# Attention in the transformer layers: V as the weight of the product, scores divided before they are transposed

## What was changed

The row sums come from ScalarE's accumulator during the exponentials, VectorE inverts them, and GpSimd divides the exponentials in place before TensorE transposes them. The product with V has V as the stationary operand (64 columns for one head) and the transposed probabilities as the moving one; the two heads of a unit write the upper and lower 64 partitions of one bank, so the output comes out transposed and `turn_o` is gone. The high and low parts are taken per unit. The lags grow by one round and the later steps of stream 0 move by one or two rounds.

```diff
-    OT_AT, WO_AT, LATE_AT, NORM_AT, NT_AT = 12, 13, 15, 16, 18
+    WO_AT, LATE_AT, NORM_AT, NT_AT = 14, 16, 18, 20
-    TLAG, PLAG, VLAG, RB, TR, TB = 2, 2, 4, 4, 3, 2
+    TLAG, PLAG, VLAG, RB, TR, TB = 2, 3, 5, 4, 3, 2
-        V = [R.sb(f"v{s}", [NT, LH, V1]) for s in two]
+        V = [R.sb(f"v{s}", [NT, LH, LD]) for s in two]
...  GpSimd, after the keys and ahead of both streams' bias additions
+                        for u in range(U):
+                            hold(pool, K.pool_passed, *rd.at(t, u + 1))
+                            for c in range(NT):
+                                own = slice(1 if ATTN_UNITS[u][1] == 0 and c % 2 == 0 else 0, 2)
+                                x = SM[u % RB][:, c, own, :]
+                                ins = nc.gpsimd.tensor_scalar(x, x, rden[u % RB][:, c:c + 1], None, ALU.mult)
+                            ins.then_inc(*shares.up())
...  VectorE
+                        def low_oT(u):
+                            (pair, g, s), name = ATTN_UNITS[u], ("o", u)
+                            part = slice(g * 2 * P, (g + 1) * 2 * P)
+                            v.wait_ge(*o_high.at(t, u + 1))
+                            nc.vector.tensor_tensor(OTL[s][:, pair, part], ring.bank(name)[:, 0:2 * P], plain(OT[s][:, pair, part]), ALU.subtract).then_inc(*ring.out(name))
+                        def invert_sums(u):
+                            v.wait_ge(*probs.at(t, u + 1))
+                            nc.vector.reciprocal(rden[u % RB][:], den[u % RB][:]).then_inc(*rd.up())
...  VectorE's round: maximum of k, copy of k - PLAG, then
+                            if k < U:
+                                invert_sums(k)
                             if k >= VLAG:
-                                (reciprocal of the sums and division of the output)
+                                low_oT(k - VLAG)
...  ScalarE's round
-                                    ins = nc.scalar.activation(x, x, ACT.Exp, bias=nmax[k % RB][:, c:c + 1], scale=-1.0)
+                                    ins = nc.scalar.activation(x, x, ACT.Exp, bias=nmax[k % RB][:, c:c + 1], scale=-1.0, accum_out=den[k % RB][:, c:c + 1])
...  (copy of k - PLAG), then
-                            if k == OT_AT:
-                                high_oT(0)
+                            if k >= VLAG:
+                                high_oT(k - VLAG)
...  TensorE's round
-                                pe.wait_ge(*probs.at(t, u + 1))
+                                pe.wait_ge(*shares.at(t, u + 1))
...
-                                for c in range(NT):
-                                    w, h = 2 * g + c % 2, 2 * pair + c // 2
-                                    for a in range(1 if w == 0 else 0, 2):
-                                        mm = nc.tensor.matmul(bank[:, c * V1:(c + 1) * V1], PT[u % TR][:, c, a, :], V[s][:, w - 1 + a, h, :],
-                                                              start=(a == 0 or w == 0), stop=(a == 1))
+                                w = 2 * g
+                                blocks = [(w, 1, 0, 2)] + ([(w - 1, 0, 0, 1)] if w else []) + [(w + 1, 3, 1, 2)]
+                                for n, (j, at, first, last) in enumerate(blocks):
+                                    for b in range(2):
+                                        part = PT[u % TR][:, 2 * b:2 * b + 2].rearrange("p w a j -> p (w a j)")[:, at * P:(at + last - first) * P]
+                                        mm = nc.tensor.matmul(bank[b * LD:(b + 1) * LD, first * P:last * P], V[s][:, j, 2 * pair + b, :], part,
+                                                              start=(n == 0), stop=(n == len(blocks) - 1))
-                            if k == OT_AT:
-                                turn_o(0)
...
-                        turn_o(1)
```

More of the change, by code:

```diff
@@ L1293, in layer_phase @@
     TURN_AT = {1: len(TILE_UNITS) - 2, 2: len(TILE_UNITS) - 1}
-    OT_AT, WO_AT, LATE_AT, NORM_AT, NT_AT = 12, 13, 15, 16, 18
+    WO_AT, LATE_AT, NORM_AT, NT_AT = 14, 16, 18, 20
     HIDDEN_PARTS = (0,), (1,), (2, 3), (4, 5)
-    U, V1 = len(ATTN_UNITS), LD + 1
-    TLAG, PLAG, VLAG, RB, TR, TB = 2, 2, 4, 4, 3, 2
+    U = len(ATTN_UNITS)
+    TLAG, PLAG, VLAG, RB, TR, TB = 2, 3, 5, 4, 3, 2
     with R.stack:
@@ L1320, in layer_phase @@
         SM, PT = ([R.sb(f"{n}{i}", [NT, 2, P]) for i in range(c)] for n, c in (("scores", RB), ("probsT", TR)))
-        nmax, rden = ([R.sb(f"{n}{i}", [NT]) for i in range(RB)] for n in ("nmax", "rden"))
+        nmax, den, rden = ([R.sb(f"{n}{i}", [NT]) for i in range(RB)] for n in ("nmax", "den", "rden"))
         halves = [R.sb(f"halves{s}", [NT, 2, 6]) for s in two]
@@ L1356, in layer_phase @@
         groups = []
-        oT_groups = lambda s: [(("oT", s, k), "V") for k in range(PAIRS_H)]
         wo_groups = lambda s: [(("wo", s, g), "V") for g in range(NT // 2)]
@@ L1373, in layer_phase @@
                 groups += [(("o", k - VLAG), "V")]
-            if k == OT_AT:
-                groups += oT_groups(0)
             if k == WO_AT:
@@ L1381, in layer_phase @@
                 groups += nT_groups(0)
-        groups += oT_groups(1)
         groups += hidden_groups(0, HIDDEN_PARTS[0]) + wo_groups(1)
@@ L1400, in layer_phase @@
         h_high = Sig(R.sem("hT_high"), STREAMS * KD, STREAMS * KD)
-        o_high = Sig(R.sem("oT_high"), STREAMS * PAIRS_H)
+        o_high = Sig(R.sem("oT_high"), U)
         n_high, n_low = Sig(R.sem("nT_high"), STREAMS * KD), Sig(R.sem("nT_low"), STREAMS * KD)
@@ L1415, in layer_phase @@
         rd = Sig(R.sem("sums_inverted"), U)
+        shares = Sig(R.sem("probs_divided"), U)
         stat = Sig(R.sem("stats_ready"), STREAMS * NT)
@@ L1471, in _ @@
                 for s in two:
-                    nc.gpsimd.memset(V[s][:, :, :, LD:V1], 1.0).then_inc(vones, 1)
                     nc.gpsimd.memset(plain(HT[s][:, 1, 0:1]), 0.0).then_inc(vones, 1)
@@ L1525, in _ @@
                             nc.gpsimd.tensor_tensor(rstd[s][:], vare[s][:], K.half[:, 0:NT], ALU.pow).then_inc(*rs.up())
-                        for x in (pstep, k_ready, roped, yb2, rs):
+                        for x in (pstep, k_ready, roped, shares, yb2, rs):
                             x.close()
@@ L1662, in _ @@
                                 nc.vector.tensor_copy(flat3(PT[(k - PLAG) % TR])[:, 4 * P + first:8 * P], ring.bank(name)[:, first:4 * P]).then_inc(*ring.out(name))
+                            if k < U:
+                                invert_sums(k)
                             if k >= VLAG:
[L1664 to L1673, removed]
+                                low_oT(k - VLAG)
                             if k == 0:
                                 scale_queries(M8 - 1)
-                            if k == OT_AT:
-                                low_oT(0)
                             if k == WO_AT:
@@ L1686, in _ @@
                         low_nT(0)
-                        low_oT(1)
                         def hidden_low(n):
@@ L1743, in _ @@
                 nc.scalar.activation(tg[:], gb[:], ACT.Tanh).then_inc(tgs, 1)
-                act.wait_ge(vones, 3 * STREAMS)
+                act.wait_ge(vones, 2 * STREAMS)
                 credit(act, ring.emptied["S"], *stored)
@@ L1774, in turned_heads, with high_oT @@
                                                      ring.bank(name)[:].rearrange("p (h j) -> p h j", h=PAIRS_H), ACT.Copy).then_inc(*ring.out(name))
[L1776 to L1779, removed]
+                        def high_oT(u):
+                            pair, g, s = ATTN_UNITS[u]
+                            act.wait_ge(*ring.ready(t, ("o", u)))
+                            nc.scalar.activation(OT[s][:, pair, g * 2 * P:(g + 1) * 2 * P], ring.bank(("o", u))[:, 0:2 * P], ACT.Copy).then_inc(*o_high.up())
                         def high_nT(s):
@@ L1800, in _ @@
                         roots(M8 - 1)
-                        for k in range(U + PLAG):
+                        for k in range(U + VLAG):
                             if k < U:
@@ L1811, in _ @@
                                 turned_heads(TURN_AT[k])
-                            if k >= PLAG:
+                            if PLAG <= k < U + PLAG:
                                 name = ("pT", k - PLAG, 0)
@@ L1816, in _ @@
                                 nc.scalar.activation(flat3(PT[(k - PLAG) % TR])[:, first:4 * P], ring.bank(name)[:, first:4 * P], ACT.Copy).then_inc(*ring.out(name))
-                            if k == OT_AT:
-                                high_oT(0)
+                            if k >= VLAG:
+                                high_oT(k - VLAG)
                         high_nT(0)
-                        high_oT(1)
                         def hidden_high(n):
@@ L1855, in _ @@
                 pe.wait_ge(consts, 4)
-                pe.wait_ge(vones, 3 * STREAMS)
+                pe.wait_ge(vones, 2 * STREAMS)
                 def turn_y(t, fresh):
@@ L1882, in turn_heads @@
```

(2 more changed lines are left out.)

## What the kernel has to compute

```python
def local_attention(q, k, v):              # a window sees itself and the one before
    ...
    sim = jnp.einsum('bhwid,bhwjd->bhwij', bq, bk)
    ...
    attn = jax.nn.softmax(sim, axis=-1)
    out = jnp.einsum('bhwij,bhwjd->bhwid', attn, bv)
    return out.reshape(b, h, n, d)

def _layer(x, wqkv, qs, ksc, wo, lg, lb, w1, b1, w2, b2):
    ...
    o = local_attention(q, k, v)
    o = o.transpose(0, 2, 1, 3).reshape(b, n, INNER)
    x = x + o @ wo
    ...                                     # shift, normalization, gated feed-forward
```

## The kernel as it stood

| | |
|---|---|
| time, median of 3 | 2299.33 us (2298.8 to 2308.28) |
| profiled execution | 2298.52 us, span 2296.8 us |
| busy in the span | PE 1852.5 us (81%), DVE 1449.0 us (63%), ACT 801.4 us (35%), POOL 544.1 us (24%) |
| one turn, projections (1365 to 1407 us) | PE 36.70 us of 42, granted clock 0.99 |
| one turn, attention, first half (1407 to 1440 us) | PE 32.00 us of 33, DVE 22.57, ACT 22.28, POOL 0.00; granted clock 0.91 |
| one turn, attention, second half (1440 to 1475 us) | PE 33.64 us of 35, DVE 25.61, ACT 14.42, POOL 3.63; granted clock 1.00 |

### Its profile

One profiled execution on the slowest core, in us unless ns is written; L12 is line 12 of the kernel. 1 busy time (PEld: TensorE's weight loads), 2 busy tenths in 40 slices (PEclk: granted clock), 3 DMA queues, 4 the chain that ended last, 5 costly groups with the idle time before them and its releaser, 6 DMA issues.

```text
span 2296.8 us, 37683 instructions
## 1 busy us (share of the span) xinstructions
PE 1852.5 (81%) x11528; PEld 1553.6 (68%) x11528; DVE 1449.0 (63%) x4249; ACT 801.4 (35%) x1635; POOL 544.1 (24%) x481
## 2 busy tenths in 40 slices
PE   7587855026647489999999999978999999999998
PEld 6565645025435369778877877866887787787796
DVE  3378875873116687577568658648656765764864
ACT  2132301001101154346346336425534533632642
POOL 1023221303742260041032113115004112211410
PEclk7588875556778799999999999998999999999999
DMA  6265512103554500010010010040001001001001
GB/s 220 100 178 141 143 63 93 38 0 88 103 110 143 168 28 5 15 39 20 19 39 20 19 39 20 11 133 1 19 19 39 20 19 39 20 19 39 20 11 47
DMA packets 127211, 132.46 MB, mean 58 GB/s; under 512 B 33068, under 2 KB 117760, under 8 KB 125984
## 3 DMA queue, kind: packets, MB, share of 16 engines
q1 hardware_dynamic: 84768, 79.35, 11.5%
q10 hardware_dynamic: 36096, 42.08, 5.3%
q0 software_dynamic: 6144, 8.52, 2.3%
HBM read 82.51 MB, written 47.42 MB: 57 GB/s over the span
## 4 chain that ended last, share of the span: by engine, by line
PE 51%; DVE 8%; issue 4%; ACT 2%; POOL 1%; ACTq 0%; DVEq 0%; POOLq 0%
PE layer_bank L124 11%; PE layer_bank L125 10%; PE layer_bank L126 10%; PE layer_bank L1991 6%; PE layer_bank L1966 4%; PE layer_bank L1980 4%; PE layer_bank L1881 2%; PE layer_bank L1889 1%; DVE layer_ss L1594 1%; DVE layer_scores L1562 1%; PE layer_bank L1907 1%; DVE layer_scores L1563 1%; DVE layer_along_t L1561 1%; DVE layer_o L1628 1%; DVE layer_scores L1636 0%
## 5 line engine op out<-in xcount | busy, mean ns | idle before, releaser
L1808 ACT ACTIVATE layer_scores<-layer_scores,layer_nmax 128x256 f32<-128x256 f32 (+1 forms) x512 | 204.6, 471 | 173.5 <-DVE layer_nmax L1654 173.5
L1513 POOL TENSOR_TENSOR layer_along_t<-layer_along_t,layer_scores 128x1024 f32<-128x1024 f32 x64 | 174.0, 2718 | 376.5 <-DVE layer_scores L1563 372.0
L1991 PE MATMUL layer_bank<-layer_v,layer_probsT 128*128 128x65 f32 x1792 | 213.4, 271 | 0.0
L1991 PEld LDWEIGHTS layer_bank<-layer_v,layer_probsT 128*128 128x128 f32 x1792 | 209.5, 192 | 0.0
L1654 DVE CUSTOM_DVE_ANT_0 layer_scores<-layer_bank,layer_mask 128x256 f32<-128x256 f32 (+1 forms) x512 | 169.4, 387 | 52.6 <-PE layer_bank L1966 51.4
L124 PE MATMUL layer_bank<-layer_wqkv_high,layer_hT 128*128 128x512 f32 x384 | 158.4, 413 | 32.9 <-DVE layer_wqkv_low_r L1548 24.4
L1521 POOL TENSOR_TENSOR layer_o<-layer_y,layer_b 128x1024 f32<-128x1024 f32 x16 | 38.2, 2386 | 535.7 <-DVE layer_y L1608 535.7
L1837 ACT ACTIVATE layer_scores<-layer_bank,layer_b_g 128x512 f32<-128x512 f32 x96 | 66.0, 688 | 266.1 <-PE layer_bank L126 266.0
L126 PE MATMUL layer_bank<-layer_wqkv_high,layer_oT 128*128 128x512 f32 x384 | 154.0, 401 | 0.0
L125 PE MATMUL layer_bank<-layer_wqkv_low_r,layer_hT 128*128 128x512 f32 x384 | 153.5, 400 | 0.0
L124 PE MATMUL layer_bank<-layer_hT,layer_w_high 128*128 128x512 f32 (+1 forms) x384 | 152.9, 398 | 0.0
(11 more groups left out here) (301 smaller groups left out, 4406.8 us busy)
## 6 DMA issues: line engine op xcount, KB each, us to landing
layer_y<-y SPq DMA_DIRECT2D x18, 512.0 KB, 4.1
mlstm_m<-running_max SPq DMA_DIRECT2D x8, 1024.0 KB, 9.2
layer_along_t<-x SPq DMA_DIRECT2D x16, 512.0 KB, 4.4
y<-layer_o ACTq DMA_DIRECT2D x16, 512.0 KB, 3.7
out<-layer_along_t ACTq DMA_DIRECT2D x16, 512.0 KB, 5.5
expert_rows<-router_row ACTq DMA_DIRECT2D x8, 528.0 KB, 4.6
nrm_ctx<-ctx SPq DMA_DIRECT2D x8, 512.0 KB, 7.3
nrm_x<-x SPq DMA_DIRECT2D x8, 512.0 KB, 7.2
```

The source lines that it names most:

```text
L1513: nc.gpsimd.tensor_tensor(T1[i][:], T1[i][:], T2[i], ALU.add).then_inc(*roped.up())
L1808: ins = nc.scalar.activation(x, x, ACT.Exp, bias=nmax[k % RB][:, c:c + 1], scale=-1.0)
L1991: mm = nc.tensor.matmul(bank[:, c * V1:(c + 1) * V1], PT[u % TR][:, c, a, :], V[s][:, w - 1 + a, h, :], start=(a == 0 or w == 0), stop=(a ...
```

## Forecast, written ahead of the run

TensorE bound the loop before (6.7 us a pair), a VectorE-ScalarE ring after (7.35 us). Per turn +3.6, +3 and +5 us against 3.8 and 2 us: net +6, eight turns +48 us, 2345 us (range 2280 to 2410).

## Timing with the edit

The edit cost 2.4% of the run time.

The changed kernel takes 2359.22 us (median of four runs, 2355.73 to 2362.38) against 2302.76 us for the kernel before, measured beside it (four runs here; the three in the table above gave 2299.33). The ratio is 1.0243 with a 95% interval of 1.0211 to 1.0275: slower by 56.5 us.

What follows compares the result with a forecast made beforehand.

Steps and rivals of the forecast that it cites:

- That TensorE's gain would not reach the end: Attention loop: cheaper V products and vanished transposes on TensorE would not shorten the time, as VectorE and ScalarE wait in a ring.
- The length of the round: ScalarE and VectorE in the attention loop: 3.9 us for a full unit, about 0.45 us less with two short blocks.
- The copy's term: ScalarE's transposed copy within a full unit's round of the attention loop: 0.57 us of the 3.9 us.
- The reads of the row sums: Reading four row sums out of ScalarE in the attention loop, priced by no row: perhaps 3 us more.
- GpSimd's division: GpSimd's divisions in the attention loop: estimated at 0.6 us a block, 2.4 us a unit, fitting under a round.
- The end of the loop: After the last units: stream 0's normalization and the first hidden product after it come about 5 us later.
- the vanished transposes of stream 1: TensorE: one of two vanished rounds of transposing finished heads, 1.9 us each, 3.8 us a turn together.
- the bias addition behind sixteen divisions: GpSimd: stream 0's bias addition of 2.39 us queues behind all sixteen units, delaying its normalization by about 5 us.
- Two microseconds of output projection hidden in TensorE's slack: Output projection on TensorE: about 2 us a turn saved by fitting into that engine's new slack.
- The loop's sum: Attention loop, per turn: +3.6 us for rounds, perhaps +3 us for reads, against vanished transposes and about 2 us of projection.

## Afterwards

### Why the prediction was right, and where its terms were off

**The main cause.** The kernel became slower because the change put ScalarE and VectorE into a closed round, whose length took TensorE's place as the pace of the attention loop: VectorE, which works in order, waits in each round for the exponentials of that round (to invert their sums) and for the high part that ScalarE takes after them, and only then makes the next maxima, for which the next exponentials wait. Two units took 6.77 us on TensorE before and take 7.55 us in this round. With the work unchanged and only these two waits of VectorE moved one round later, the pace fell to 6.55 us and the time from 2359.22 to 2332.53 us (1.0243 and 1.0125 of the kernel before, measured beside each); with the row sums left out, which shortens the round, to 2316.22 us. Moving the wait for the high part alone took the pace to 6.82 us but not the time (2356.41 us), since its bank came free later and the end of the loop grew by 1.7 us; moving the other wait alone was not run. With GpSimd's division left out the pace stayed at 7.55 us, so the engine with the highest busy share wasn't the cause. The closed round is not the whole of it: with both waits moved the kernel was still 1.25% slower than the kernel before (interval 0.94 to 1.57%), because GpSimd's division then set the pace and because more is lost behind the loop. In the balance of the 7.6 us that a turn grew by, the loop has 2.7 us and what follows it 4.8 us: 3.2 us in its end, where the normalization comes late and TensorE idles, and 1.6 us in the feed-forward part, whose first products start at the lower clock.

**That TensorE's gain would not reach the end** was right. It is real: with the two waits moved and the division left out, the loop ran at 5.74 us for two units, 7.3 us a turn under the kernel before, and the whole took 2283.25 us (measured once). The closed round, with GpSimd's division as the floor behind it, gave back 10.0 us a turn in the loop (61.1 against 51.1 us).

**The length of the round** was forecast as 3.9 us for a full unit without the reads of the sums, and it was 3.90 us with them. The equal numbers are luck. The terms were read as durations of single instructions, but consecutive instructions of one engine overlap: the copy of 0.47 us lets the next begin after 0.37 us, the low part of 0.42 us after 0.34 us. The copy's term, 0.57 us, was that of 512 columns, too: with the lag of three rounds a full unit's round copies the 384 columns of a short unit. With the reads left out the full round measured 3.52 us. With the reads the forecast came to about 7.9 us for two units; 7.55 us were measured.

**The reads of the row sums**, given as perhaps 3 us a turn with no row to price them, cost more: each read shows 0.19 us in the trace and adds 0.09 to 0.10 us, four in a unit, and leaving them out saved 4.4 us from the first scores to the last and 43 us in all, 5.4 us a turn.

**GpSimd's division** was said to fit under a round at 0.6 us a block. It does, but barely: a block of 256 columns takes 0.92 us, the eight blocks of two units (two of them of 128 columns) 6.6 us, against 7.55 us. The estimate took the time for a column from an addition of 1024 columns, another operation and shape. The consequence was missed: once the round is opened, GpSimd is the next floor, at 6.55 us, only 0.2 us under the pace of the kernel before.

**The end of the loop** was given 5 us more and 1.9 us less for the vanished transposes of stream 1, and grew by 3.2 us (1.6 and 1.6), which fits. The reason given, the bias addition behind sixteen divisions, was only part of it: with it moved ahead of the last division the normalization's factor came 1.5 us earlier after the last scores, of the 2.6 us it had been late, and the end of the loop was 1.3 us shorter. With the division left out the end was 2.2 us shorter. Where the last microsecond comes from is not shown.

**Two microseconds of output projection hidden in TensorE's slack** was wrong. From the scores of unit 14 to those of unit 15, 9.7 us pass with the projection in between, a round of 3.8 us and all of the projection's 5.8 us. VectorE needed the scores that stood behind the projection in TensorE's order, and nothing had been made ahead. The loop's sum was met all the same: 3.6 us for the round, 3 us for the reads, less 1.9 us for one round of transposes and these 2 us, make +2.7 us a turn, and +2.7 us were measured. That is luck: the pace was forecast to slow by about 2 us a turn more than it did, and this term was 2 us too good.

**The clock** wasn't in the sum. After TensorE's idle time of 3.27 us at the end of the loop the granted clock was 0.50, the lower of its two levels, and the first twelve hidden products started over 4.43 us instead of 2.88. That is 1.6 us a turn, some 13 us in all, of the size by which the forecast (2345 us) fell short; the other errors of the sum nearly cancelled, as said above.

### What to carry to other kernels

When work moves from the engine that sets the pace to others, write down for each of them, in program order, what it waits for within one round; if the waits of two in-order engines lead back to each other in the same round, the sum of that circle is the new pace, though neither is busy all the time. Take that sum from the distances of starts, not from durations. Then look for the next floor before opening the circle: here it lay only 1 us lower, and with the longer end it kept the change from paying.

### What the runs showed of the hardware that was not expected

Two products whose stationary operands have 64 columns each, with different moving data, ran side by side: in the changed kernel the instructions of the two heads start in pairs, and the pair at 1459.80 us spans 0.44 us where each of the two lasts 0.43 us. In the steady rounds the twelve instructions of a full unit (1024 columns of moving data for the two heads, float32) started over 1.02 us, where the sixteen that loaded 128 columns of probabilities each needed 1.83 us (1438.05 to 1439.88 us before). The Trainium skill's page TensorEngine Tiling (Array Packing), section Performance Considerations, recommends this exchange of the two operands when the moving side has 64 columns or fewer (here 64 of V and the column of ones); the trace agrees for TensorE's part. The same page of the Trainium skill, subsection PSUM Bottleneck, says that after a fourfold speedup the copying out of PSUM may become the limit, and to use both ScalarE and VectorE for it. Here both were used, the products became 1.8 times as fast, and the limit that came, 7.55 us for two units, lay on these two engines, but by their order rather than by their busy time (22.59 and 19.05 of 30.90 us).

GpSimd's multiplication by one value per partition took 0.92 us for 256 columns, 3.6 ns a column, more per column than its multiplication of two operands of 512 columns (1.045 us, 2.0 ns). ScalarE's accumulator is read by an instruction of its own, 0.09 to 0.10 us of ScalarE's time for each exponential.
